# Context rows of the blocked batches loaded as twelve consecutive rows per partition

**Profiler page.** One profiled execution on the slowest core, in us unless ns is written; L12 is line 12 of the kernel. 1 busy time (PEld: TensorE's weight loads), 2 busy tenths in 40 slices (PEclk: granted clock), 3 DMA queues, 4 the chain that ended last, 5 costly groups with the idle time before them and its releaser, 6 DMA issues.

```text
span 122.4 us, 2482 instructions
## 1 busy us (share of the span) xinstructions
PE 117.3 (96%) x824; PEld 101.2 (83%) x824; DVE 91.9 (75%) x210; ACT 90.6 (74%) x138; POOL 94.3 (77%) x71
## 2 busy tenths in 40 slices
PE   6979999999999999999999999999999999999990
PEld 4766889889899999999998999989988894454880
DVE  2277999767889697949999984975578967677751
ACT  4599988899379888966988986957894759756100
POOL 3089369699999999999999999999999976910000
PEclk9999999999999999999999999999999999999999
DMA  3999999999999999999154064320050000001054
GB/s 96 330 312 193 180 240 143 255 239 206 221 238 230 236 208 296 198 311 157 34 185 162 0 202 141 101 78 0 0 161 11 8 0 0 0 0 43 0 168 140
DMA packets 28969, 17.51 MB, mean 143 GB/s; under 512 B 19608, under 2 KB 28060, under 8 KB 28956
## 3 DMA queue, kind: packets, MB, share of 16 engines
q1 hardware_dynamic: 28952, 17.34, 61.5%
q10 hardware_dynamic: 4, 0.00, 0.0%
HBM read 16.29 MB, written 1.05 MB: 142 GB/s over the span
## 4 chain that ended last, share of the span: by engine, by line
PE 88%; DMA 5%; ACT 2%; SPq 1%; DVE 1%; issue 0%
PE pv L769 20%; PE ring L734 12%; PE pv L773 10%; PE scores L747 10%; PE scores L751 10%; PE scores L752 10%; PE scores L793 9%; PE ring L809 6%; DMA cn<-in_ctx_dram 5%; PE pv L793 1%; PE ring L793 1%; ACT chl_a L494 1%; PE ring L732 1%; DVE cTl_a L601 1%; ACT gate L542 0%; ACT x2T L528 0%
## 5 line engine op out<-in xcount | busy, mean ns | idle before, releaser
L479 ACT ACTIVATE pT_hi<-ring 128x512 fp32r<-128x512 f32 (+1 forms) x32 | 15.5, 513 | 11.6 <-PE ring L734 11.5
L601 DVE TENSOR_TENSOR pT_lo<-ring,pT_hi 128x512 fp32r<-128x512 f32 (+1 forms) x32 | 18.1, 580 | 5.2 <-ACT pT_hi L479 5.1
L421 POOL TENSOR_TENSOR chl_a<-cn,chl_a 128x1024 fp32r<-128x1024 f32 x8 | 19.2, 2404 | 1.1 <-ACT chl_a L494 1.1
L618 DVE CUSTOM_DVE_ANT_0 sp<-scores,bias 128x1024 f32<-128x1024 f32 (+1 forms) x16 | 15.6, 981 | 5.3 <-PE scores L752 4.6
L421 POOL TENSOR_TENSOR chl_b<-cn,chl_b 65x256 fp32r<-65x256 f32 (+1 forms) x8 | 13.3, 1661 | 7.3 <-ACT chl_b L494 7.2
L769 PE MATMUL pv<-chl_a,pT_hi 128*128 128x256 f32 x128 | 18.4, 286 | 0.0
L769 PEld LDWEIGHTS pv<-chl_a,pT_hi 128*128 128x128 f32 x128 | 16.4, 189 | 0.6 <-issue 0.3
L734 PE MATMUL ring<-ident,sp 128*128 128x128 f32 (+1 forms) x104 | 14.8, 272 | 0.0
L514 ACT ACTIVATE sp<-sp,nb,sc 128x1601 f32<-128x1601 f32 x8 | 13.8, 1726 | 1.3 <-DVE nb L626 1.1
L436 POOL TENSOR_TENSOR wq<-ws,wg 128x1024 bf16<-128x1024 f32 x6 | 14.3, 2390 | 0.5
L429 POOL TENSOR_TENSOR cTl_a<-cr,cTh_a 128x1024 fp32r<-128x1024 f32 x6 | 14.4, 2401 | 0.1
(11 more groups left out here) (81 smaller groups left out, 267.3 us busy)
## 6 DMA issues: line engine op xcount, KB each, us to landing
cn<-in_ctx_dram SPq DMA_DIRECT2D x12, 512.0 KB, 6.1
cb<-in_ctx_dram SPq DMA_DIRECT2D x36, 128.0 KB, 5.5
ws<-in_L_ffn_w_gating_dram SPq DMA_DIRECT2D x4, 512.0 KB, 6.5
ws<-in_L_ffn_w_linear_dram SPq DMA_DIRECT2D x2, 512.0 KB, 3.8
out_dram<-xs SPq DMA_DIRECT2D x8, 128.0 KB, 1.9
mrow<-in_mask_BxS_bk_dram SPq DMA_DIRECT2D x4, 200.1 KB, 5.9
xs<-in_x_dram SPq DMA_DIRECT2D x1, 512.0 KB, 5.3
cn<-in_ctx_dram SPq DMA_DIRECT2D x4, 65.0 KB
```

Source lines behind the costliest of these rows:

```text
L421: nc.gpsimd.tensor_tensor(chl(b, g)[0:parts, :, D:2 * D], cn[0:parts, t0:t1, :], chl(b, g)[0:parts, :, 0:D].bitcast(f32), ALU.subtract).th ...
L479: nc.scalar.activation(dst, bank_view(f, size), ACT.Copy, scale=-FOLD if f[0] == "X" else 1.0).then_inc(hi_ready, 1)
L601: nc.vector.tensor_tensor(dst, bank_view(f, size), hi.bitcast(f32), ALU.subtract).then_inc(freed, 1)
L618: nc.vector.tensor_tensor_reduce(out=sp[:, j % 2, cols], in0=banks[:, at_col:at_col + cols.stop - cols.start], in1=bias[:, b % 2, cols], s ...
```

**Starting point.**

- time, median of 3 runs: 124.66 us (124.62 to 124.80)
- the profiled execution's own time: 124.17 us
- its span in the profile: 122.4 us
- TensorE matmul / weight load busy: 117.3 us (96%) / 101.2 us (83%)
- VectorE, ScalarE, GpSimd busy: 91.9, 90.6, 94.3 us
- DMA: 28969 packets, 17.51 MB, mean 143 GB/s; 19608 under 512 B, 28060 under 2 KB
- transposes of probabilities (L734, ring<-ident,sp): 104

**Computes.**

```python
x = x + tanh(g_xattn) * attn(layernorm(x), ctx, mask)
x = x + tanh(g_ffn) * ffn(layernorm(x))

def attn(h, m, mask):
    scores = einsum('bsd,bmd->bsm', h, m) / sqrt(D)
    scores = where(mask[:, None, :], scores, -1e30)
    out = einsum('bsm,bmd->bsd', softmax(scores), m)
    return out                      # zeros where no key is valid

def ffn(x):                         # operands cast to fp8 e4m3, results bf16
    return ((gelu(x @ w_gating[0])) * (x @ w_gating[1])) @ w_linear
```

**Patch.** For the blocked batches `cn` is now loaded as for batch 0, with key 12p+t on partition p and block t, so that the four rows of a group lie next to each other in memory. Since `sp` of those batches stays in natural key order, the transpose of block t takes the columns 12p+t of `sp`, every twelfth column, in place of 128 consecutive ones. The tail and batch 0 are as they were. The tile `cb`, the order lists and all other steps are unchanged.

```diff
-                rows = ctx_2048[b, 0:NF * P, :].rearrange("(t p) d -> p t d" if b in BLOCKED else "(p t) d -> p t d", t=NF)
+                rows = ctx_2048[b, 0:NF * P, :].rearrange("(p t) d -> p t d", t=NF)
                 sp_eng.dma_start(cn[:, t0:t1, :], rows[:, t0:t1, :]).then_inc(c_in[g], 16)
...
                     t0, t1, parts = group(g)
-                    todo = [(bank[0:parts, (t - t0) * P:(t - t0 + 1) * P], sp[:, j % 2, t * P:t * P + parts], P)
-                            for t in range(t0, t1)]
+                    cols = [sp[:, j % 2, t * P:t * P + parts] for t in range(t0, t1)]
+                    if g < NG - 1 and j // QT in BLOCKED:
+                        rows = sp[:, j % 2, 0:NF * P].rearrange("p (k t) -> p k t", t=NF)
+                        cols = [rows[:, t, :] for t in range(t0, t1)]
+                    todo = [(bank[0:parts, i * P:(i + 1) * P], c, P) for i, c in enumerate(cols)]
```

More of the change, by code:

```diff
@@ L718, in fill @@
                     t0, t1, parts = group(g)
-                    todo = [(bank[0:parts, (t - t0) * P:(t - t0 + 1) * P], sp[:, j % 2, t * P:t * P + parts], P)
-                            for t in range(t0, t1)]
+                    cols = [sp[:, j % 2, t * P:t * P + parts] for t in range(t0, t1)]
+                    if g < NG - 1 and j // QT in BLOCKED:
+                        rows = sp[:, j % 2, 0:NF * P].rearrange("p (k t) -> p t k", t=NF)
+                        cols = [rows[:, t, :] for t in range(t0, t1)]
+                    todo = [(bank[0:parts, i * P:(i + 1) * P], c, P) for i, c in enumerate(cols)]
                 else:
```

**Predicted.** The prediction took TensorE to bound the kernel where the change acts. Stride costs of 0.5 and 0.6 us, less 0.2 us from transfers, made 0.9 us more, for 125.6 us, range 124.5 to 130.5 us.

**Effect.** Change in run time: +0.87%.

| | before | after |
|---|---|---|
| median, 22 runs each, us | 124.03 | 125.07 |
| ratio to before, 95% interval | | 1.0087 (1.0069 to 1.0105) |
| the profiled execution's own time, us | 124.17 | 124.50 |
| its span, us | 122.4 | 122.7 |
| TensorE matmul / weight load busy, us | 117.3 / 101.2 | 118.1 / 102.3 |

The change made the kernel slower by 0.87%; 0.87% of 124.03 us is 1.08 us. The ratio is an estimate of its own, not the quotient of the two medians, and leaves out one slow run of the kernel after, of 127.07 us at a granted clock of 0.986. (The first three times of before, 124.66 us in the median, lay high; with 22 runs it is 124.03 us. In the diff ahead one pattern is misprinted: the view of `sp` is `rearrange("p (k t) -> p t k", t=NF)`, so that `rows[:, t, :]` is every twelfth column, as the prose says.)

What follows compares the result with a forecast made beforehand.

Steps and rivals of the forecast that it cites:

- TensorE sets the time where the change acts: In the two 10 us stretches shown, TensorE is busy for 10.00 us each and has 88% of the span, DMA 5%.
- Longer runs free nothing that TensorE waits for: Nine 512 KB loads of batches 1 to 3 go to 4 KB runs; nothing in the saturated stretches waits for them.
- the credit of 0.2 us: Loads of batches 1 to 3: at most 0.2 us taken off the time for going from 1 KB to 4 KB runs.
- the first term: 72 strided transposes at 7 ns each, read from centred-x transposes at 8 bytes: 0.5 us more.
- The wider step costs more: Probability weight loads at 48 bytes rather than 8 may last longer still: 0.6 us more in the likeliest case.
- another 58 ns: Possible further growth of each of the 72 weight loads at 48 bytes, beyond that seen at 8 bytes.
- upper bound of 4.2 us: 72 weight loads each 58 ns longer with none of it hidden: 4.2 us more, to about 129.3 us.
- The sum: Whole kernel: 0.5 us known spacing plus 0.6 us more, less 0.2 us from transfers, so 0.9 us slower.
- The rival in which the stride hides completely: Stride cost hides, and fewer packets bring blocked tiles and weights earlier in the first 20 us: about 124.2 us; chance faster 0.13.

**Why the direction and the size of the prediction came out right.**

The main cause: between 20 and 100 us TensorE works without a gap and sets the end, and 72 of its transposes now load a float32 operand from columns 48 bytes apart. Each weight load lasts 222 ns in place of 140, most of that is hidden behind matmuls, and about 17 ns per transpose is not. All these transposes together take 1.20 us longer on the chain. With the strided read put in alone, and the loads left as they were (the same work, though probabilities and context rows no longer belong together), the kernel took 125.19 us against 124.13, a ratio of 1.0108 (1.0075 to 1.0141); the whole change had 1.0087 (1.0069 to 1.0105).

- **TensorE sets the time where the change acts: right.** It is busy for all of the 80 us before and after. Whatever a transpose there costs more, the end comes later by: the 118 transposes in that stretch are busy for 18.05 us in place of 16.93, or 1.12 us more, and the medians are 1.04 us apart.
- **Longer runs free nothing that TensorE waits for: right, but the credit of 0.2 us for them was not there.** The packets fell from 28969 to 25513. With that alone the kernel took 124.06 us against 124.13, a ratio of 1.0001 (0.9982 to 1.0020). A gain of 0.2 us, 0.16%, is inside that interval, and nothing speaks for it: the 512 KB loads land in 6.0 us as against 6.1, and TensorE waits for nothing between 20 and 100 us, before or after. The prediction itself said that nothing there waits for the loads, which gave the credit no ground.
- **A milder stride in the same kernel gives the first term, 7 ns times 72, or 0.5 us: the right kind of row, a little small.** It was read from four transposes of the centred x, at a step of 8 bytes. With the probabilities read at a step of 8 bytes, a row of nine transposes, eight of them strided, takes 1.07 us on the chain in place of 0.98: 11 ns each, or 0.8 us for 72. All the pieces of the chain that transpose these probabilities add up to 9.04 us against 8.32, 0.72 us more, and the kernel took 124.74 us against 124.13, 0.6 us more.
- **The wider step costs more, though the load grows by far less than another 58 ns: right.** The prediction put 0.6 us on it, within an upper bound of 4.2 us; the bound had a reason, the 0.6 us had no row behind it. The load grew from 208 ns at 8 bytes to 222 ns at 48, and the same pieces of the chain from 9.04 to 9.52 us, 0.48 us more. That the guess came this near is luck.
- **The sum: 0.9 us forecast, 1.08 us measured.** The stride was forecast at 1.1 us, before the credit, and the chain shows 1.20 us. The three terms missed by 0.2, 0.1 and 0.2 us (0.5, 0.6 and -0.2 us forecast, 0.72, 0.48 and nothing that can be seen on the chain), in part against one another. Of the predicted 125.6 us, 0.63 us is the level of before, forecast from three times with a median of 124.66 us, where 22 give 124.03.
- **The rival in which the stride hides completely and earlier tiles speed up the first 20 us did not come about.** Neither half did: the chain shows 0.49 to 0.52 us for four transposes where it had 0.44, and the transposes of probabilities began at 20.3 us before and at 19.8 us after. The 0.5 us between them do not come from the longer runs: with the loads of the kernel after and contiguous reads they began at 20.1 us, and the median time stayed that of the kernel before.

What is hidden and what is not can be read off one pair of rows. The load lasts 82 ns longer (222 against 140) and the transpose costs 17.5 ns more (a row of nine, eight of them strided, takes 1.12 us in place of 0.98), so about a fifth shows. The Trainium skill, "TensorE: Matmul & The Clock Gate", under "Step-by-step: what each phase is for", has TensorE pull weight loads ahead of matmuls in flight. The trace agrees: in the kernel after, a row of eight such loads begins at 90.91 us, while the four matmuls ahead of it are busy until 91.29 us and its own matmuls begin at 91.12 us, and 79% of the longer load (64.5 of 82 ns) never reaches the chain.

One other explanation was looked at in the traces: strided reads that fight with DMA writes for the on-chip memory. In the kernel after, four transposes take 0.52 us at 39.58 us, in a stretch with a DMA share of 1.01, and 0.52 us at 84.71 us, in one with 0.02; the same two groups of the kernel before, at 40.03 and 84.28 us, take 0.44 us each. The cost is there with and without transfers.

The row of nine gives a little too much, 72 times 17.5 ns or 1.26 us, as not every group shows the full cost: the four at 56.01 us took 0.49 us. The sum over all the pieces, 1.20 us, is 16.7 ns for each of the 72. From there to what the stretch (1.1 us) and the medians (1.04 us) show, 0.1 to 0.2 us are left, and their cause stays open.

**What to carry to other kernels.**

Longer runs in a load are worth something only where somebody waits for that load; here 3456 fewer packets were worth nothing that can be seen, as TensorE waited for nothing between 20 and 100 us. The price was paid on the one engine with no slack, so look at what a new layout makes the bounding engine read. To cost a strided operand, look in the same trace for an instruction that already reads with a stride, and take the spacing of a row of them on the chain, not the duration of the record: the record here said 82 ns, the chain 17.

**What the runs showed of the hardware.**

A float32 weight load of 128x128 for a transpose lasts 140 ns from contiguous columns, 208 ns with a step of 8 bytes, 209 ns with 16, and 222 ns with 48, all at a granted clock of 1.00. Most of the rise, 68 of 82 ns, comes with the first step away from contiguous, and going from 8 to 16 bytes added 1 ns to the load. In a row of nine (eight of them strided), a transpose at 8 or 16 bytes cost 11 ns more and one at 48 bytes 17.5 ns more.

The Trainium skill, "SBUF — State Buffer", in its note on cachelines under "Door 1: The DMA port swizzle", has 16-byte lines, full speed with at least two hits on a line, and a free stride of up to 4 for fp32. The measurement differs for this instruction and decides: a step of 8 bytes, with two elements to a line, already made the load 68 ns longer (208 against 140) and the kernel 0.48% slower (0.23 to 0.72), and one of 16 bytes, a stride of 4, made it 69 ns longer and the kernel 0.75% slower (0.53 to 0.98).
